# Six spare matmuls ahead of the wait for queries at the start of an attention row

**Trace summary.** One profiled execution on the slowest core, in us unless ns is written; L12 is line 12 of the kernel. 1 busy time (PEld: TensorE's weight loads), 2 busy tenths in 40 slices (PEclk: granted clock), 3 DMA queues, 4 the chain that ended last, 5 costly groups with the idle time before them and its releaser, 6 DMA issues.

```text
span 1307.5 us, 36488 instructions; the slowest of 8 cores (1292.4 to 1307.5 us)
## 1 busy us (share of the span) xinstructions
PE 1144.1 (88%) x16072; PEld 982.4 (75%) x16072; DVE 822.2 (63%) x1355; ACT 432.8 (33%) x837; POOL 458.4 (35%) x420
## 2 busy tenths in 40 slices
PE   0977999999997999999999997599676999999997
PEld 0643888888886888888888885355376999999996
DVE  6825888986992111112333335955558999999996
ACT  1443676765764000001100001000024555555542
POOL 0335474211100600001000001945236777777751
PEclk9985998986997999999999998799897999999998
DMA  9368678887644000000000000000000000000000
GB/s 250 75 163 186 124 146 155 159 145 131 144 83 179 3 3 3 3 3 3 3 3 2 3 3 2 1 1 0 1 1 1 2 1 2 7 1 1 8 1 7
DMA packets 64246, 65.42 MB, mean 50 GB/s; under 512 B 16513, under 2 KB 59985, under 8 KB 63577
## 3 DMA queue, kind: packets, MB, share of 16 engines
q1 hardware_dynamic: 53417, 56.01, 19.3%
q0 software_dynamic: 3536, 4.06, 2.2%
q10 hardware_dynamic: 7136, 3.02, 1.0%
HBM read 56.43 MB, written 10.69 MB: 51 GB/s over the span
## 4 chain that ended last, share of the span: by engine, by line
PE 70%; DVE 9%; DMA 8%; issue 5%; POOL 4%; SPq 2%; DVEq 1%; ACT 1%; POOLq 0%; ACTq 0%
PE ps L1246 25%; PE ps L1364 14%; PE ps L1282 6%; PE ps L1349 6%; PE ps L1184 4%; DVE pad L1573 4%; DMA pad<-values 3%; PE ps L1171 3%; POOL work L666 2%; PE ps L1112 2%; PE ps L1159 2%; DMA qparts<-work 2%; PE ps L1315 2%; PE ps L1213 1%; DMA XG<-in_x 1%
## 5 line engine op out<-in xcount | busy, mean ns | idle before, releaser
L1246 PE MATMUL ps<-pad,w1T 128*64 128x96 f32 x6840 | 327.0, 249 | 34.0 <-DVE pad L1573 33.9
L1246 PEld LDWEIGHTS ps<-pad,w1T 128*64 128x64 f32 x6840 | 291.3, 137 | 68.8 <-DVE pad L1573 67.0
L1364 PE MATMUL ps<-Fwin,pad 128*128 128x176 f32 x1296 | 220.1, 316 | 10.7 <-issue 5.7
L1573 DVE SCALAR_TENSOR_TENSOR pad<-ps,pad 128x96 f32<-128x96 f32 x190 | 48.9, 258 | 285.1 <-PE ps L1246 285.1
L1364 PEld LDWEIGHTS ps<-Fwin,pad 128*128 128x128 f32 x1296 | 196.2, 192 | 12.6 <-issue 7.1
L750 POOL TENSOR_TENSOR pad<-pad 128x768 f32<-128x768 f32 x108 | 160.7, 1489 | 83.9 <-PE ps L1349 64.7
L666 POOL TENSOR_TENSOR work<-pad 128x392 f32<-128x392 f32 (+1 forms) x52 | 72.5, 1423 | 195.3 <-DVE pad L1449 195.3
L1015 ACT ACTIVATE pad<-ps 128x384 f32<-128x384 f32 x216 | 94.3, 488 | 92.8 <-PE ps L1349 92.5
L1349 PE MATMUL ps<-cst,pad 128*128 128x128 f32 x693 | 98.0, 277 | 11.9 <-POOL pad L750 7.4
L782 ACT ACTIVATE tiny<-tiny 128x1 f32<-128x1 f32 x4 | 0.8, 202 | 321.2 <-DVE tiny L1440 321.2
L1514 DVE TENSOR_REDUCE pad<-ps 128x8 f32<-128x968 f32 x72 | 83.6, 1162 | 36.7 <-PE ps L1159 36.3
(11 more groups left out here) (219 smaller groups left out, 1613.4 us busy)
## 6 DMA issues: line engine op xcount, KB each, us to landing
pad<-qparts SPq DMA_DIRECT2D x72, 192.0 KB, 6.4
pad<-values SPq DMA_DIRECT2D x144, 64.3 KB
qparts<-work SPq DMA_DIRECT2D x12, 576.0 KB, 4.3
XG<-in_x SPq DMA_DIRECT2D x4, 1152.0 KB, 12.5
XG<-in_x SPq DMA_DIRECT2D x12, 384.0 KB, 9.4
work<-in_L_conv_feat_s SPq DMA_DIRECT2D x1, 4096.0 KB
work<-kparts SPq DMA_DIRECT2D x36, 96.0 KB, 4.3
pad<-in_qmask POOLq DMA_DIRECT2D x12, 264.0 KB, 5.4
```

The source lines that it names most:

```text
L1246: m = mm(ps[o, bank, 0:W], w1T[:, t, o], rows[:, src, t:t + W], start=False, stop=(t == 8))
L1364: i = mm(ps[:, 3 * (c % 2) + j // 2, 256 * (j % 2):256 * (j % 2) + WINS * CPG], PTS[(2 * c + j // 3) % 4][0:WK, 128 * (j % 3):128 * (j % 3 ...
L1573: V.scalar_tensor_tensor(out=rw, in0=ps[:, bank, 0:W].unsqueeze(1), scalar=0.0, in1=rw, op0=ALU.max, op1=ALU.add).then_inc(S["row_new"], 1)
```

**Starting point.**

- time, median of 3 runs: 1316.22 us (1306.0, 1316.22, 1317.72)
- profiled execution, its own time: 1309.59 us
- its span on the slowest core, core 7: 1307.5 us (the others 1292.4 to 1301.7)
- mean granted TensorE clock, core 7: 0.939 (the others 0.940 to 0.950)
- busy on core 7: PE 1144.1 us (88%), DVE 822.2 (63%), ACT 432.8 (33%), POOL 458.4 (35%)
- lines of the attention tiles on PE, in the chain that ended last: L1184 4%, L1171 3%, L1159 2%, L1213 1%

**Task.**

```python
def _L0_conv_ref(x, qkv_w, qkv_b, proj_w, proj_b):
    ...
    qkv = jax.lax.conv_general_dilated(x, qkv_w, ..., feature_group_count=C)   # 3x3 depthwise
    ...
    k_win = k[:, R, Cc]      # 8x8 keys of each query: dilation 2, windows shared by blocks of 2x2
    v_win = v[:, R, Cc]
    logits = jnp.einsum('bijnd,bipjqnd->bijnpq', q * scale, k_win)
    attn = jax.nn.softmax(logits.reshape(B, H, W, HEADS, KS * KS), axis=-1)
    out = jnp.einsum('bijnpq,bipjqnd->bijnd', attn, v_win)
    ...
    out = jnp.einsum('bchw,oc->bohw', out, proj_w[:, :, 0, 0]) + proj_b[None, :, None, None]

x = x + _L0_conv_ref(_gn(x), ...)      # the attention
x = x + _L1_conv_ref(_gn(x), ...)      # 190 row steps of a 9-tap convolution, each on the last one's result
x = x + _L2_conv_ref(_gn(x), ...)      # a 3x3 convolution
x = x + _L3_conv_ref(_gn(x), ...)      # a deformable convolution
```

**Modification.** From the third row on, the first scores of a row are preceded by six matmuls of 128 by 512 columns (bf16) into the first of the two banks that these scores are about to fill. They stand ahead of the two waits for the row's queries and masks. The wait for the buffers' last reader (`s_sub`) moves ahead of all of them.

```diff
 WARM = (12, 4, 4, 4, 4, 4)
+ROW_WARM = 6
...
             def scores(n):
 
                 tr, tc = divmod(n, TC)
+                if n >= 2:
+
+                    pe.wait_ge(S["s_sub"], n - 1)
                 if tc == 0:
+                    if tr >= 2:
+                        keep_warm(2 * (n % 2), ROW_WARM)
                     pe.wait_ge(S[f"q_in{tr % 2}"], 16 * 6 * (tr // 2 + 1))
                     pe.wait_ge(S[f"qm_in{tr % 2}"], 16 * (tr // 2 + 1))
-                if n >= 2:
-
-                    pe.wait_ge(S["s_sub"], n - 1)
                 for h in range(HEADS):
```

**Predicted.** The prediction took PE to bound the kernel where the change acts: 13.0 us of spare matmuls, less 2.4 hidden and 2.9 returned by the clock, is +7.7 us on 1312.4 us, so 1320 us, range 1309 to 1331 us.

**After the run.** The edit cost 1.4% of the run time.

| | before | after |
|---|---|---|
| time, median | 1314.16 us (4 executions) | 1332.46 us (4 executions, 1330.16 to 1336.26) |
| ratio | 1 | 1.0144, 95% interval 1.0108 to 1.0179 |
| span of the profiled execution, slowest core | 1307.5 us (core 7) | 1332.2 us (core 0) |
| first scores to last projection, mean of the 8 cores | 270.9 us | 281.7 us |
| the second layer's row steps, mean | 398.2 us | 397.8 us |

Now and then an execution is slow whatever the kernel, with the cores of one die (0 to 3 or 4 to 7) over 1% longer than the other's at a lower granted clock; ratios, and means and counts of executions, leave these out (of the change's four the one of 1336.26 us), medians do not.

The account below looks back on a forecast made before the run.

Parts of the forecast that it names:

- Where PE is the bound, 1.30 us of spare matmuls in each of ten rows is 13.0 us: In the attention's PE chain, six spare matmuls take 1.30 us; the ten rows from the third on add 13.0 us.
- 2.4 us of them hide in the waits for queries: On the slowest core, PE's three later waits for queries, 2.9 us in all, hide 2.4 us of the spare matmuls.
- The clock gives back 2.9 us: Behind the longest wait for queries, low clock lost about 3.4 us of PE work; a busy PE keeps 2.9 us.
- The sum, +7.7 us, and 1320 us: Whole kernel: 13.0 - 2.4 - 2.9 = +7.7 us on a mean of 1312.4 us, giving 1320 us.
- one more stretch of low clock, at 1339 us: Rival: nothing hides and another half-clock stretch costs about 10 us, giving 1339 us; slower by over 1% had chance 0.16.

**Why the prediction missed.**

In this part the clock loss is the sum of length x (1 - granted clock), and a length at full clock is the length less that loss; both are means of the 8 cores. The attention is the stage from the first scores to the last projection, and an issue pause is one in which PE waits for no semaphore.

**Where PE is the bound, 1.30 us of spare matmuls in each of ten rows is 13.0 us.** Right. Four of them took 0.87 us in the trace before, six took 1.30 us after. At full clock the attention grew by 12.4 us, and by 13.0 us in a second profile of the same kernel (standard errors 1.0 and 1.3 us).

**2.4 us of them hide in the waits for queries.** Somewhat too large. Over 11 executions of the change the whole kernel grew by 11.4 us at full clock (standard error 0.5), so 1.6 us were hidden, and in the two profiles 0.6 us and nothing. The waits did go: pauses of PE of 0.6 us and more in the attention that end on the queries' transfer fell from 3.1 to 0.8 us per core. But issue pauses rose from 5.2 to 7.9 us. With the six placed at the fourth tile of a row 4.1 us were absorbed, with twelve at the first 4.0 us in the profile.

**The clock gives back 2.9 us.** The right size, and with luck: 1.6 us in the first profile, 4.7 in the second, out of 16.4 us lost before, and 4.4 us (standard error 1.0) over the 11 executions. But the step took every return from one wait for queries and left the rest as it was, and the rest moved. Of the times that the clock fell in the attention, on all 8 cores, 7 of 31 were around a wait for queries before, and 4 of 37 with the change; 12 were around an issue pause before and 23 with it (by the longest pause of PE next to the fall; 8 in each are the end of the stage). On the slowest core PE stopped for 2.32 us in the middle of the scores right behind the six, and the clock went to half.

**The sum, +7.7 us, and 1320 us.** As the sum for the attention it held: in 12 further executions the kernel's median was 1320.26 us, and the mean of the cores was 7.0 us above before's. The 1332.46 us lie outside 1309 to 1331 us, and the step that failed is the one that added the attention's account to the total as if nothing after that stage could move. In the measured profile it was +10.8 us in the attention on average, and on cores 0 and 1, which set the time, another 22 us from a granted clock of 0.81 after 860 us, in the third layer and the start of the fourth. I had priced one more stretch of low clock, at 1339 us, but inside the attention, at half clock and with a chance of 0.16 for all that is slower by over 1%. The range left no room for a slowest core that has a bad stretch elsewhere.

**The main cause.** The kernel is slower because the spare matmuls take PE's own time in a stage that PE bounds: 13.0 us are put in; over 11 executions 11.4 us of them arrive at full clock (12.4 and 13.0 us in two profiles), 4.4 us come back as clock (1.6 and 4.7 us), and 7.0 us are left. With the six gone and only the wait moved, the kernel took 1315.11 us, a ratio of 1.0019 with an interval that holds 1; with twelve, 25.9 us put in, the time at full clock grew by 21.1 us. This accounts for about 7 to 11 us. The rest of the first 18 us is the 0.81 stretch in the profiled execution, and low clock of unknown cause on one or two cores in the others. That the change causes this stretch is not borne out: it was absent from the profiles with six again and with twelve, and a core over 15 us above the median was in 1 of 11 executions of the same kernel and in 7 of 39 of the kernel before. What causes it is open.

**What the account doesn't say.** It is no proof that columns alone are the cost. With six matmuls of only 8 columns in the same places the cores' mean still rose by 5.4 us (standard error 1.5): 1.4 us at full clock and 3.9 us of clock loss. So to take away only the columns saves 1.6 of the 7.0 us, no more than the noise. In the profile of this variant issue pauses were 9.8 us per core, and the clock fell 47 times in place of 31, 30 of them around an issue pause (24.8 us lost). Cost and return are not independent: in the profiles six full-width matmuls pay 12 to 13 us and lose 12 to 15 us of clock, 8-column ones pay 2.7 and lose 24.8.

**What to carry to other kernels.**

Filling a wait with spare work pays only in executions of the code in which the wait is there: count the rows without it at full price, and check what PE does just behind the filler, since a pause of another kind can follow it and let the clock fall all the same. Take a stage apart into its length at full clock and the clock loss, in the mean of all cores; with six and with twelve full-width matmuls the two moved against each other, with 8 columns both grew, and the total alone (282.0, 281.7 and 282.7 us for 8 columns, six and twelve) hides it. With eight cores and a metric of the slowest, leave room in a range for one core's bad stretch in a stage that the change does not touch.

**What the runs showed of the hardware.**

- A granted clock of 0.81, neither of the two levels 1.0 and 0.5, on cores 0 and 1 for 130 us between 860 and 1021 us, with 129 matmuls in 50 us against 157 at full clock.
- Spare matmuls on 32 rows by 32 columns of the array, 512 columns streamed, left a clock loss of 31.8 us in the attention; full-width ones of the same streaming time left 14.8 and 11.7 us.
- All 30 issue pauses of 0.6 us and more (the longest 4.3 us) in the attention of the 8 cores with the change ended 1.2 to 1.9 us after a 16,384-byte packet of the instruction queue.
- 60 added matmuls of 8 columns raised these pauses from 5.2 to 9.8 us per core and the clock loss of the attention from 16.4 to 24.8 us, at 2.7 us of length at full clock.
